# Graph layer's edge stream: each group finished ahead of the next one's exponents, last group stored in halves, end reordered

## The diff under test

VectorE finishes weigh and scans of a group before the exponents of the next one, and ScalarE's order follows. The last group's four copies are interleaved with its decays and stored in two halves. GpSimd waits once more for each group (its slot is now freed by two engines). At the end VectorE scales each third in two halves, ScalarE's exponentials and roots change places among the row copies, `first_norm(2)` comes ahead of `second_norm(0)`, and the feed-forward's second product on TensorE is split off and, for the first third, placed behind the third one's rows.

```diff
-            for q in range(4):
-                sp.wait_ge(piece_taken, q + 1)
-                cols = last_rows(q) if q < 3 else slice(Z1 // 4 * 3, SUM1)
+            for half in range(2):
+                sp.wait_ge(piece_taken, 2 * half + 2)
+                cols = slice(0, Z1 // 2) if half == 0 else slice(Z1 // 2, SUM1)
                 sp.dma_start(edges_of(sums1)[:, J - 16:J, cols], sums1_by_edge[(G16 - 1) % 2][:, :, cols]).then_inc(sums1_out[(G16 - 1) % 2], 16)
...
                     pool.wait_ge(x1_ready, g - SLOTS + 1)
+                    pool.wait_ge(diffs_ready, g - SLOTS + 1)
...
-            pool.wait_ge(scanned1, 4 * late + 4)
             for half in range(2):
+                pool.wait_ge(scanned1, 4 * late + 2 * half + 2)
                 rows = slice(Z1 // 2 * half, Z1 // 2 * half + Z1 // 2)
...
-            exponents(0)
             for g in range(G16 - 1):
+                exponents(g)
                 weigh(g)
-                if g < G16 - 2:
-                    exponents(g + 1)
                 run_sums(g)
             exponents(G16 - 1)
             last_run_sums()
...
-                dve.tensor_tensor(zs[:, part], node_sums[:, part, :, 0:C], over_n(e[:, 0], n), ALU.mult)
-                dve.tensor_tensor(xs_self[:, part], hn[:, part, :].unsqueeze(2).to_broadcast([P, n, HEADS, C]),
-                                  over_n(e[:, 1], n), ALU.mult).then_inc(scaled1, 1)
+                for some in (slice(part.start, part.start + 4), slice(part.start + 4, part.stop)):
+                    n, of = some.stop - some.start, slice(some.start - part.start, some.stop - part.start)
+                    dve.tensor_tensor(zs[:, some], node_sums[:, some, :, 0:C], over_n(e[:, 0, of], n), ALU.mult)
+                    dve.tensor_tensor(xs_self[:, some], hn[:, some, :].unsqueeze(2).to_broadcast([P, n, HEADS, C]),
+                                      over_n(e[:, 1, of], n), ALU.mult).then_inc(scaled1, 1)
...
             first_norm(1)
+            first_norm(2)
             second_norm(0)
-            first_norm(2)
...
+            def group_ready(g):
+
+                take_values(g)
+                take_exps(g)
+                if g + 1 < G16:
+                    act.activation(al2[1 - g % 2][:, 0, :, 0:1], m[g % 2][:, :, 16:17], ACT.Copy).then_inc(m_carried, 1)
+                weight_column(g)
                 if g >= 1:
                     carry_sums(g - 1)
                 decays(g, 0)
                 decays(g, 1)
...
+            for g in range(G16 - 1):
+                group_ready(g)
                 if g >= 1:
                     take_sums1(g - 1, 0)
-                if g < G16 - 2:
-                    weights(g + 1)
                 decays(g, 2)
                 decays(g, 3)
-                if g < G16 - 2:
-                    if g >= 1:
-                        take_sums1(g - 1, 1)
-                    keep_max(g)
-                    weight_column(g + 1)
+                if g >= 1:
+                    take_sums1(g - 1, 1)
+                keep_max(g)
...
             end = G16 - 1
-            take_values(end)
-            take_exps(end)
-            weight_column(end)
-            carry_sums(end - 1)
-            decays(end, 0)
-            decays(end, 1)
-            keep_max(end - 1)
-            take_sums1(end - 2, 1)
+            group_ready(end)
             decays(end, 2)
+            keep_max(end)
+            take_piece(0)
             decays(end, 3)
-            keep_max(end)
-            for q in range(4):
-                take_piece(q)
+            take_piece(1)
+            take_piece(2)
+            take_piece(3)
...
-            first_of, second_of, third_of = (pairs_of(part) for part in thirds)
             node_exp(0)
-            for g in first_of:
+            take_rows(0)
+            node_exp(1)
+            for g in range(1, 5):
                 take_rows(g)
-            node_exp(1)
             variance_root(thirds[0])
-            for g in second_of[0:2]:
-                take_rows(g)
+            take_rows(5)
             node_exp(2)
-            for g in second_of[2:4]:
-                take_rows(g)
+            take_rows(6)
+            take_rows(7)
             take_quads(0)
             relus(0)
+            take_rows(8)
             variance_root(thirds[1])
...
-                pe.wait_ge(scaled1, k + 1)
                 for g in pairs_of(part):
+                    pe.wait_ge(scaled1, 2 * k + 1 if 2 * g < part.start + 4 else 2 * k + 2)
                     turn_rows(g)
...
             gat(0)
             gat(1)
             turn_quads(0)
-            ffn(0)
+            ffn1(0)
             gat(2)
-            turn_quads(1)
-            ffn(1)
-            turn_quads(2)
-            ffn(2)
+            ffn2(0)
+            for k in (1, 2):
+                turn_quads(k)
+                ffn1(k)
+                ffn2(k)
```

More of the change, by code:

```diff
@@ L411, in _ @@
             pool.wait_ge(sums1_out[0], 8 * G16)
-            pool.wait_ge(sums1_out[1], 8 * G16 + 48)
+            pool.wait_ge(sums1_out[1], 8 * G16 + 16)
             gather_row(end_rows, sums1, head_end[:, 0:1], EP - 1, heads_landed)
@@ L810, in _ @@
             dve.wait_ge(sums1_out[0], 8 * G16)
-            dve.wait_ge(sums1_out[1], 8 * G16 + 48)
+            dve.wait_ge(sums1_out[1], 8 * G16 + 16)
             dve.wait_ge(merged_out, 16)
@@ L836, in first_norm @@
                 dve.wait_ge(gat_done, k + 1)
-                dve.wait_ge(scaled1, k + 1)
+                dve.wait_ge(scaled1, 2 * k + 2)
                 dve.tensor_tensor(nt[:, part, :], nt[:, part, :], banks[:, 3, 0:C * n].rearrange("p (a c) -> p a c", c=C), ALU.add).then_inc(gat_read, 1)
@@ L1040, in take_values @@
                 act.activation(x_by_c[g % 2], rows1[:, g % SLOTS, :, HEADS:HEADS + C].rearrange("p j c -> p c j"), ACT.Copy).then_inc(x1_ready, 1)
[L1042 to L1047, removed]
             def keep_max(g):
@@ L1097, in _ @@
                 decays(g, 1)
+            act.wait_ge(pens_ready, 1)
+            take_pen(0)
+            take_pen(1)
+            for g in range(G16 - 1):
+                group_ready(g)
                 if g >= 1:
                     take_sums1(g - 1, 0)
-                if g < G16 - 2:
-                    weights(g + 1)
                 decays(g, 2)
                 decays(g, 3)
-                if g < G16 - 2:
-                    if g >= 1:
-                        take_sums1(g - 1, 1)
-                    keep_max(g)
-                    weight_column(g + 1)
+                if g >= 1:
+                    take_sums1(g - 1, 1)
+                keep_max(g)
             def take_piece(q):
@@ L1161, in relus @@
                 ins.then_inc(ffn_out, 1)
-            first_of, second_of, third_of = (pairs_of(part) for part in thirds)
             node_exp(0)
-            for g in first_of:
+            take_rows(0)
+            node_exp(1)
+            for g in range(1, 5):
                 take_rows(g)
-            node_exp(1)
             variance_root(thirds[0])
-            for g in second_of[0:2]:
-                take_rows(g)
+            take_rows(5)
             node_exp(2)
-            for g in second_of[2:4]:
-                take_rows(g)
+            take_rows(6)
+            take_rows(7)
             take_quads(0)
             relus(0)
+            take_rows(8)
             variance_root(thirds[1])
-            for g in third_of[0:3]:
+            for g in range(9, 13):
                 take_rows(g)
-            variance_root(thirds[0])
-            for g in third_of[3:5]:
-                take_rows(g)
+            variance_root(thirds[2])
             take_quads(1)
             relus(1)
-            variance_root(thirds[2])
+            variance_root(thirds[0])
             take_quads(2)
@@ L1371, in turn_quads, with ffn1 @@
                 ins.then_inc(nodes_turned, 1)
-            def ffn(k):
+            def ffn1(k):
                 first = quads(thirds[k])[0]
@@ L1390, in ffn, with ffn2 @@
                 ins.then_inc(ffn_done, 1)
+            def ffn2(k):
                 pe.wait_ge(ffn_out, k + 1)
```

## The program it belongs to

```python
xp = (x @ W_gat).reshape(n, H, C)                  # H = 8 heads, C = 32
alpha = leaky_relu(a_src[src] + a_dst[dst], 0.2)
m = segment_max(alpha, dst)
ea = exp(alpha - m[dst])
attn = ea / (segment_sum(ea, dst)[dst] + 1e-16)
out = segment_sum(xp[src] * attn[..., None], dst).mean(axis=1) + bias
h = layer_norm(out + x)
y = layer_norm(relu(h @ w1 + b1) @ w2 + b2 + h)
```

## Where the time went without the edit

| what | value |
|---|---|
| median of 3 runs | 1426.69 us (1426.29 to 1427.92) |
| profiled execution | 1421.79 us, span 1420.0 us |
| busy VectorE, GpSimd, ScalarE, TensorE | 1081.0, 946.4, 714.6, 632.9 us |
| L398, the gathers of the stream | 416 of 956 ns, 397.6 us busy |
| L759, the scans of groups 0 to 24 | 100 of 2469 ns, 241.0 us busy |
| L1085, the copies by edge | 48 of 3920 ns, 188.2 us busy |

### One profiled run, no edit

The page is one execution under the profiler, slowest core; times in us unless marked ns, Lnnn a source line. Parts: engine busy times, 40 slices in busy tenths (PEclk is TensorE's granted clock), DMA queues, the critical chain, the costliest instruction groups (busy, mean ns, idle before and its releaser), DMA issues.

```text
span 1420.0 us, 13528 instructions
## 1 busy us (share of the span) xinstructions
PE 632.9 (45%) x4173; PEld 279.2 (20%) x4173; DVE 1081.0 (76%) x1212; ACT 714.6 (50%) x1166; POOL 946.4 (67%) x945
## 2 busy tenths in 40 slices
PE   6239999999999999997100000000000000000286
PEld 5213333333333333332000000000000000000175
DVE  9628999999999999997414877787778777883264
ACT  0025555655555555554000567766777667763022
POOL 0777777777777777760777777777777777752510
PEclk9999999999999999999555555555555555555576
DMA  9031111111111111110121134433443344329200
GB/s 290 11 86 25 39 46 40 40 45 40 39 39 39 46 39 39 47 29 23 18 65 20 28 138 145 145 105 123 145 145 120 108 145 145 136 85 188 81 23 12
DMA packets 78737, 111.05 MB, mean 78 GB/s; under 512 B 49985, under 2 KB 65389, under 8 KB 75338
## 3 DMA queue, kind: packets, MB, share of 16 engines
q1 hardware_dynamic: 48282, 88.50, 18.6%
q0 software_dynamic: 30384, 21.69, 7.7%
HBM read 34.78 MB, written 75.45 MB: 78 GB/s over the span
## 4 chain that ended last, share of the span: by engine, by line
POOL 32%; issue 23%; PE 22%; DVE 16%; ACT 4%; DMA 3%; POOLq 0%; DVEq 0%; ACTq 0%; SPq 0%
POOL area_b L398 27%; PE banks L1242 9%; DVE area_b L590 6%; PE banks L1252 3%; PE banks L1222 2%; DVE area_b L569 2%; DMA sums<-area_a 2%; POOL at_starts L377 2%; PE banks L1200 1%; DVE area_b L759 1%; POOL agg L359 1%; POOL at_starts L390 1%; PE banks L1336 1%; ACT area_a L915 1%; DVE area_b L571 1%
## 5 line engine op out<-in xcount | busy, mean ns | idle before, releaser
L368 POOL DMA_INDIRECT area_a<-node_table,src_s x416 | 432.6, 1040 | 126.9 <-issue 119.8
L398 POOL DMA_INDIRECT area_b<-src_table,src_s x416 | 397.6, 956 | 126.8 <-issue 126.8
L590 DVE TENSOR_TENSOR area_b<-banks,area_b 128x1024 f32<-128x1024 f32 x312 | 370.5, 1215 | 15.8 <-PE banks L1242 12.5
L1242 PE MATMUL banks<-area_b 32*128 32x512 f32 x1248 | 289.9, 649 | 8.5 <-DVE area_b L590 5.5
L1321 PE MATMUL banks<-ident_s,chain_area 128*8 128x128 f32 x1 | 0.4, 377 | 574.1 <-DVE chain_area L786 574.1
L759 DVE TENSOR_TENSOR_SCAN area_b<-banks,area_b 128x1122 f32<-128x1122 f32 x100 | 241.0, 2469 | 0.1
L1085 ACT ACTIVATE area_a<-area_b 128x2112 f32<-128x2112 f32 x48 | 188.2, 3920 | 0.0
L1252 PE MATMUL banks<-area_b 128*32 128x512 f32 x1248 | 166.6, 607 | 0.0
L1063 ACT ACTIVATE banks<-area_e 128x1056 f32<-128x1056 f32 x104 | 107.0, 1045 | 58.6 <-DVE area_b L759 58.1
L935 ACT ACTIVATE area_b<-banks 128x512 f32<-128x512 f32 x104 | 61.5, 592 | 122.3 <-PE banks L1222 122.3
L1242 PEld LDWEIGHTS banks<-area_b 32*128 32x128 f32 x1248 | 94.0, 185 | 140.4 <-issue 50.8
(11 more groups left out here) (235 smaller groups left out, 1104.2 us busy)
## 6 DMA issues: line engine op xcount, KB each, us to landing
sums<-area_a SPq DMA_DIRECT2D x25, 2176.0 KB, 6.9
at_starts<-area_a SPq DMA_DIRECT2D x1, 6656.0 KB, 21.9
area_a<-node_table,src_s POOLq DMA_INDIRECT x416, 2.3
area_a<-at_starts SPq DMA_DIRECT2D x26, 256.0 KB
sums<-area_a SPq DMA_DIRECT2D x26, 256.0 KB
area_b<-src_table,src_s POOLq DMA_INDIRECT x416
area_b<-emb SPq DMA_DIRECT2D x104, 20.0 KB
at_starts<-zero_f SPq DMA_DIRECT2D x1, 1664.0 KB, 10.0
```

Of the source, the lines that this page charges most:

```text
L368: pool.indirect_dma_start(xs_ring[:, c % AHEAD, j % TC, :], None, node_table0, bass.IndirectOffsetOnAxis(ap=src_s[:, j:j + 1], axis=0)).th ...
L398: pool.indirect_dma_start(rows1[:, g % SLOTS, j % 16, :], None, src_table1, bass.IndirectOffsetOnAxis(ap=src_s[:, j:j + 1], axis=0)).then_ ...
L590: dve.tensor_tensor(prod[:, c % 4, ORDER[o]], rep[:, n % 2], hid[:, c % 2, :].unsqueeze(1).to_broadcast([P, 2, CE]), ALU.mult).then_inc(pr ...
L1242: ins = pe.matmul(rep[:, n % 2, k, :], w_u[rows, slot, :], x_t[rows, c % 2, :], start=True, stop=True)
```

## Expected

GpSimd's gathers were taken to set the pace through the second layer's edge stream. From 1426.7 us, minus 19 at the heads' gather, minus 7 at the end, plus 1 for extra waits: 1401.7, about 1401 us, range 1395 to 1409.

## On the chip

New time over old: 0.9816, so faster.

The changed kernel takes 1400.3 us (median, 1398.0 to 1402.4), the old one beside it 1426.5: a ratio of 0.9816, 95% interval 0.9804 to 0.9828, so 26 us faster. On another occasion it took 1398.0 us against 1424.1 (0.9826, 0.9810 to 0.9843).

A forecast was written before the change was run, and what follows sets the result against it.

The forecast's parts named there:

- the 19 us forecast ahead of the heads' gather: Behind the stream's last gather: 9.4 us from earlier copying of the pieces plus 9.7 us from a shorter last store.
- The stream keeps its length: Second layer's edge stream: VectorE's group work makes 16.5 us, inside GpSimd's 20.1 us spacing, so nothing changes there.
- The extra wait in each group: GpSimd in the stream: its added wait, 22 times, costs 1 us in all.
- The last scan 5.4 us earlier: VectorE's last group: exponents start at 1265.59 instead of 1270.95, so the last scan ends at 1283.6 instead of 1288.97.
- the last piece 9.4 us earlier: ScalarE's last group: three pieces copied between scans, the last in 1.9 us, ending near 1285.5 instead of 1294.95.
- The last store 9.7 us shorter: Last group's store: a half on a nearly empty queue takes at most 6.58 us instead of 16.31.
- 7 us at the end: Node end: second third's exponential follows the first row copy, TensorE's second third starts 7 to 8 us earlier, 7 kept.
- The strongest way to be slower: Stream: ScalarE's 3.9 us copies hold up two decays per group, 24.3 us each, about 1506 us; slower given 0.02.

## Afterwards

### Why the prediction was right, and where it was not

The time and the direction came out as forecast: 1401 us against 1400.3 measured, in a range of 1395 to 1409. The sum did not: counted in the traces, the 19 us forecast ahead of the heads' gather were too large by 7.6 us and the 7 us behind it too small by 6.2, and that the two cancelled is luck.

**Main cause.** The changed kernel is 26 us faster. In the traces 13.2 us of that fall in the node end, from the gather of the heads to the last instruction (107.40 to 94.19 us); with the old node end put back alone, the stretch took 107.41 us and the kernel 1411.6 us, and the place of one exponential on ScalarE alone is worth 7.5 us. The other 11.4 us come ahead of the heads' gather (572.48 to 561.04 us), from storing the last group in halves and from the new order: with the stream's old order and stores in halves this stretch was 563.86, 8.6 less than before, and with the new order and quarters 566.09, 6.4 less.

**The stream keeps its length: right.** GpSimd's 416 gathers run from first to last issue in 523.1 us before and after. The extra wait in each group, put at 1 us, cost nothing that can be seen.

**The last scan 5.4 us earlier, the last piece 9.4 us earlier: wrong.** The piece was copied at the same time, 1294.9 us, which is 1.2 us earlier counted from the last gather, and the new order was worth 2 to 3 us. The prediction took the last group's exponents at their old 2 us; they took 9.1, as GpSimd's two copies of the group before now fell on them. A scan of 0.44 us and an addition of 0.29 us lasted 4.10 and 3.82 us, each until a copy was done. With the copies held back until the exponents were done, both took their old times, the last piece was done 23.35 us after the last gather in place of 31.7 in the old kernel, and the heads' gather came 6.25 us earlier. So 8.4 of the predicted 9.4 us were there and all but 1.2 were lost to this collision; the missing 1.0 is about what the late rows of the section below cost. In the old kernel the same copies ran beside multiplications and scans that read one operand from PSUM, and these kept their 1.2 and 2.5 us; the two that were held up read both from SBUF. The Trainium skill, in SBUF — State Buffer, section Who interferes with whom, says: "A DVE instruction with two SBUF inputs contends with a GpSimd instruction that reads SBUF, not with one that only writes it". The traces agree: 4.10 for 0.44 us with two SBUF inputs, no difference with one. Where the copies would fall could have been worked out in advance: they wait for ScalarE's copy of group 24's running maximum, which stood behind the last group's first decays and was done at 1276.4 us, and which the new order puts right behind group 24's work, done at 1268.2, as its scans end.

**The last store 9.7 us shorter: right.** It took 6.50 us in place of 16.31. A quarter cost the queue 5.3 us, half as many bytes as a half that took 6.50, so fewer, larger stores were what counted. With halves in the old stream order, where the pieces are still copied in one row, the last store took 7.08 us and the heads' gather came 39.63 us after the last gather in place of 49.36: there the halves alone give the 9.7. In the new order, where the pieces are spread between the scans, quarters put back alone cost 5.05 us in the trace.

**7 us at the end: right in mechanism, too small.** VectorE no longer waits 8.05 us for the second third's exponential, and TensorE has that third's rows 8.0 us earlier behind the heads' gather (40.05 for 48.05 us), as forecast. But the end shrank by 13.2 us. What was not priced is TensorE's clock. Before, TensorE waited 5.09 us for the second third, and the rows began at a granted clock of 0.52; the third's began at 0.51. After, there is no such wait and the clock stays at 1.00. The second third's rows take 10.78 us for 12.31, the third's 12.08 for 13.66, and the first third's second product 1.95 for 3.62: 4.8 us, most of the missing 6.2; another 1.0 is that 8.0 us were priced at 7. Not every execution keeps all of it: in two other kernels with this node end the third's rows began at the lower clock, and the end took 97.3 to 97.5 us. With the exponential alone put back behind the row copies, TensorE waited 2.94 us, ran at 0.50 again, and the kernel took 1405.5 us against 1398.0 beside it: 7.5 us for one instruction's place, of which 1.6 us, in the third's rows, are not shown to be its own. The other 5.7 of the 13.2 us came with the rest of the node end's edits together (each third scaled in halves, roots, norms, products); no run took these apart.

**The strongest way to be slower** was that ScalarE's copies hold up two decays in each group. They do not: the four scans of a group take 9.65 us, as before.

### What to carry to other kernels

When an order is changed so that one engine gets to its work earlier, work out where the other engines' work then falls, too: a copy on GpSimd that was harmless beside instructions reading PSUM cost 7 us beside two short ones with both inputs in SBUF. A wait of TensorE between stages can cost more than its own length: here, after 2.94 us of waiting, the next stage began at a granted clock of 0.50 and took 2.6 us longer. A sum that lands on the measured time is no proof of its terms; compare each stretch.

### What the runs showed that was not expected

Every second group's rows landed late in the changed stream: the groups' starts are 23.8 and 16.4 us apart in turn, where they were 20.1 apart. With the old stream order and all else new they stay 20.1 apart, so the new order brings it about. The gather issued at 1244.28 us was followed by its group's start 6.97 us later, and 2.32 us in the old kernel. The store of an earlier group, 2,176 KB, is issued at 1244.10, with that gather; in the timeline of SyncE it is the first of three:

```profile
1244.10 32.45 SPq L341 DMA_DIRECT2D sums<-area_a  x3
```

In the old kernel's timeline that queue starts a store at 1237.13, well ahead of the gather at 1243.14. It cost the last group about 1 us (1267.67 for 1264.38 + 2.3 = 1266.7). That the store holds back the gathers is read from this coincidence only; no run took it apart.
